# Another order of the setup's jobs and loads, and another PSUM place for the last head pair's values

**Trace summary.** How to read it: one execution, slowest core, us unless ns; L and a number is a source line. 1 busy time by engine, 2 the same in 40 slices (tenths; PEclk the granted TensorE clock), 3 DMA queues, 4 the chain that set the end, 5 groups by cost and what they waited for, 6 DMA issues and landing times.

```text
span 274.4 us, 6249 instructions; the slowest of 8 cores (269.5 to 274.4 us)
## 1 busy us (share of the span) xinstructions
PE 251.7 (92%) x2422; PEld 205.9 (75%) x2422; DVE 195.6 (71%) x379; ACT 187.7 (68%) x234; POOL 165.2 (60%) x147
## 2 busy tenths in 40 slices
PE   1599799998999999999999999999999999999992
PEld 0159679887777778887888788788878877877881
DVE  3469766998695379567967896796579468917754
ACT  2259585554767776788677777767786778679750
POOL 2057701123498777976797779778767977790001
PEclk9999799999999999999999999999999999999998
DMA  6687732250003001200300030003000000000000
GB/s 135 171 254 222 230 74 76 80 163 0 0 4 84 3 1 43 47 0 4 84 3 2 1 87 0 2 13 74 3 0 4 0 2 1 4 3 0 2 0 19
DMA packets 17548, 12.99 MB, mean 47 GB/s; under 512 B 10040, under 2 KB 14912, under 8 KB 17520
## 3 DMA queue, kind: packets, MB, share of 16 engines
q1 hardware_dynamic: 14688, 12.31, 16.7%
q10 hardware_dynamic: 2832, 0.29, 1.1%
HBM read 12.38 MB, written 0.20 MB: 46 GB/s over the span
## 4 chain that ended last, share of the span: by engine, by line
PE 67%; DVE 12%; issue 6%; ACT 5%; DMA 5%; POOL 4%; ACTq 1%; DVEq 0%; POOLq 0%
PE CT L643 23%; PE ST L615 14%; PE DB L689 7%; PE DB L672 5%; PE ST L620 4%; PE CT L559 4%; ACT PR L867 4%; DMA emb_s<-in_emb 3%; DVE mx L1110 3%; POOL xe L386 2%; DVE ST L1139 2%; DVE W1S L1154 2%; DMA MR<-nm 1%; DVE K L1154 1%; PE DB L444 1%
## 5 line engine op out<-in xcount | busy, mean ns | idle before, releaser
L423 POOL TENSOR_TENSOR PL<-PR,PH 128x512 fp32r<-128x512 f32 x112 | 142.4, 1298 | 40.5 <-ACT PH L874 39.9
L867 ACT ACTIVATE PR<-ST 128x1024 f32<-128x1024 f32 x60 | 61.6, 1027 | 41.5 <-DVE ST L1139 27.7
L1110 DVE TENSOR_REDUCE mx<-DB 128x4 f32<-128x1024 f32 x56 | 67.8, 1222 | 8.4 <-PE DB L672 7.2
L874 ACT ACTIVATE PH<-PR 128x1024 fp32r<-128x1024 f32 x64 | 67.9, 1060 | 6.3 <-ACT PR L867 0.4
L643 PE MATMUL CT<-PH,xh 64*128 64x512 f32 x256 | 51.1, 395 | 0.5 <-DVE ctx_s L1161 0.5
L643 PE MATMUL CT<-PH,xl 64*128 64x512 f32 x256 | 50.3, 389 | 0.0
L643 PE MATMUL CT<-PL,xh 64*128 64x512 f32 x256 | 50.1, 388 | 0.0
L615 PE MATMUL ST<-Qh,K 64*128 64x256 f32 x368 | 38.4, 287 | 2.5 <-ACT PR L867 1.3
L615 PEld LDWEIGHTS ST<-Qh,K 64*128 64x128 f32 x368 | 30.1, 185 | 9.8 <-ACT PR L867 6.1
L392 POOL TENSOR_TENSOR W1S<-W,W1S 128x512 fp32r<-128x512 f32 x6 | 7.8, 1298 | 39.9 <-ACT W1S L805 39.9
L1139 DVE TENSOR_TENSOR ST<-ST,edge 128x180 f32<-128x180 f32 x15 | 5.2, 350 | 33.0 <-PE ST L620 33.0
(11 more groups left out here) (208 smaller groups left out, 448.2 us busy)
## 6 DMA issues: line engine op xcount, KB each, us to landing
W<-in_w SPq DMA_DIRECT2D x16, 256.0 KB, 4.0
tab<-bias_by_distance SPq DMA_DIRECT2D x8, 384.0 KB, 3.3
edge<-bias_by_distance SPq DMA_DIRECT2D x16, 90.0 KB, 3.4
xe<-in_x SPq DMA_DIRECT2D x2, 512.0 KB, 8.0
PR<-in_wqT SPq DMA_DIRECT2D x1, 512.0 KB, 8.8
PR<-in_wkT SPq DMA_DIRECT2D x1, 512.0 KB, 7.0
PR<-in_wvT SPq DMA_DIRECT2D x1, 512.0 KB, 4.6
PR<-in_wo SPq DMA_DIRECT2D x1, 512.0 KB, 4.7
```

Source lines behind the costliest of these rows:

```text
L423: nc.gpsimd.tensor_tensor(PL[:, n % RS, :, h, :], PR[:, n % RP, :, h, :], raw(PH[:, n % RS, :, h, :]), ALU.subtract).then_inc(lo_done, 1)
L867: nc.scalar.activation(PR[:, n % RP, :, :, :].rearrange("p i h q -> p h i q"), score_place(n)[:, :].rearrange("p (h i q) -> p h i q", i=2, ...
L874: nc.scalar.activation(PH[:, n % RS, :, :, :], PR[:, n % RP, :, :, :], ACT.Copy).then_inc(hi_done, 1)
L1110: nc.vector.reduce_max(mx[:, :, t, 2 * c:2 * c + 2], place_of("max", j, g)[:, :].rearrange("p (h s k) -> p h s k", h=2, s=2), AX).then_inc ...
```

**Timings so far.**

- time, median of 3: 275.14 us (274.39 to 275.33)
- the profiled execution's own time: 276.4 us
- span of its slowest core: 274.4 us (cores 269.5 to 274.4)
- TensorE matmuls busy: 251.7 us, 92% of the span
- VectorE, ScalarE, GpSimd busy: 195.6, 187.7, 165.2 us
- chain that ended last: TensorE's share: 67%

**Computes.**

```python
xn = layernorm(x)
q, k, v = xn @ Wq, xn @ Wk, xn @ Wv                  # 16 heads
scores = einsum("bhqd,bhkd->bhqk", q, k) + bias       # bias: rel_bias_emb by distance bucket
s = (softmax(scores) @ v, heads joined) @ Wo
logits = xn @ Wr + br                                 # top 2 of 8 experts, softmax of the two
h = relu(xn @ W1[e] + b1[e]);  y_e = h @ W2[e] + b2[e]
out = x + s * silu(sum over e of gate_e * y_e)
```

**Modification.** Three things are done. The order of the jobs on all four engines in the setup is another: the bias products come ahead of the own tokens, the low part of expert 0's weights is made by VectorE instead of GpSimd, the marks are the first setup job of GpSimd, the token splits and some others lie elsewhere. The loads are in another order: ScalarE's queue issues only the embedding, and the rest goes through SyncE's queue. And a table gives each job its PSUM place (0 is ST, 1 and 2 are DB0 and DB1, 3 is CT); for the jobs up to the last pair it comes to the places of before. In the last pair the values are summed in DB1, and the output products of the last two pairs go to CT. The wait before a job in a place follows from the job that had it before.

```diff
--- before.py
+++ after.py
@@ -82,26 +82,26 @@
 
 
 TENSOR_ORDER = jobs(
-    "warm.0 xq.0 warm.1 u.0 warm.2 warm.3 u.1 a.0 up.0 a.1 route.0 q.0 x.0 down.0 up.1 a.2 a.3 x.1 x.2 k.0 up.2 q.1 "
-    "b.0 m.0 k.1 x.3 up.3 k.2 k.3 m.1 down.1 b.1 down.2 up.4 m.2 m.3 m.4 down.3 m.5 gt.0 m.6 up.5 m.7 m.8 m.9 "
-    "down.4 m.10 q.2 m.11 down.5 m.12 m.13 q.3 up.6 m.14 m.15 k.4 up.7 k.5 down.6")
+    "warm.0 u.0 xq.0 warm.1 u.1 warm.2 a.0 up.0 a.1 x.0 warm.3 route.0 q.0 down.0 a.2 a.3 x.1 up.1 x.2 k.0 q.1 up.2 "
+    "b.0 m.0 x.3 k.1 up.3 k.2 k.3 m.1 down.1 b.1 down.2 m.2 up.4 m.3 m.4 down.3 m.5 gt.0 m.6 up.5 m.7 m.8 m.9 "
+    "down.4 m.10 q.2 m.11 down.5 m.12 m.13 q.3 up.6 m.14 k.4 m.15 up.7 k.5 down.6")
 SCALAR_ORDER = jobs(
-    "own.0 xq.0 w.0 u.0 stats.0 u.1 norm.0 a.0 stats.1 hidden.0 a.1 w.1 x.0 padded.0 q.0 exp.0 w.2 a.2 a.3 w.3 x.1 "
-    "x.2 k.0 hidden.1 q.1 b.0 b.1 w.4 k.1 xh.0 x.3 hidden.2 k.2 k.3 b.2 hidden.3 b.3 w.5 xh.1 gt.0 hidden.4 "
-    "hidden.5 w.6 q.2 q.3 w.7 hidden.6 xh.2 k.4 xh.3 hidden.7 k.5 row.0")
+    "own.0 w.0 u.0 xq.0 stats.0 a.0 u.1 norm.0 stats.1 hidden.0 a.1 padded.0 w.1 x.0 q.0 exp.0 w.2 xh.0 a.2 a.3 x.1 "
+    "w.3 x.2 k.0 hidden.1 q.1 b.0 b.1 x.3 k.1 w.4 k.2 k.3 hidden.2 b.2 b.3 hidden.3 w.5 gt.0 hidden.4 w.6 hidden.5 "
+    "w.7 q.2 xh.1 q.3 hidden.6 k.4 xh.2 row.0 k.5 hidden.7 xh.3")
 VECTOR_ORDER = jobs(
-    "own.0 xq.0 stats.0 scale.0 stats.1 a_low.0 scale.1 shift.0 norm.3 a_low.1 x_low.0 q_low.0 compare.0 a_low.2 "
-    "a_low.3 lift.0 x_low.1 x_low.2 k_low.0 q_low.1 pick.0 w_low.3 m_max.0 k_low.1 x_low.3 sum.0 k_low.2 k_low.3 "
-    "m_max.1 sum.1 w_low.4 sum.2 xh_low.0 m_max.2 m_max.3 m_max.4 sum.3 m_max.5 m_max.6 m_max.7 m_max.8 m_max.9 "
-    "sum.4 m_max.10 q_low.2 m_max.11 sum.5 m_max.12 m_max.13 q_low.3 m_max.14 m_max.15 combine.0 xh_low.1 k_low.4 "
-    "k_low.5 sum.6")
+    "own.0 xq.0 w_low.0 stats.0 scale.0 stats.1 a_low.0 scale.1 shift.0 norm.3 a_low.1 x_low.0 q_low.0 compare.0 "
+    "a_low.2 a_low.3 x_low.1 x_low.2 k_low.0 lift.0 q_low.1 pick.0 w_low.3 m_max.0 sum.0 x_low.3 k_low.1 w_low.4 "
+    "k_low.2 k_low.3 sum.1 m_max.1 sum.2 m_max.2 w_low.5 m_max.3 m_max.4 sum.3 m_max.5 m_max.6 m_max.7 m_max.8 "
+    "m_max.9 sum.4 m_max.10 q_low.2 m_max.11 sum.5 m_max.12 m_max.13 q_low.3 m_max.14 m_max.15 combine.0 k_low.4 "
+    "k_low.5 xh_low.1 sum.6")
 POOL_ORDER = jobs(
-    "w_low.0 norm.1 w_low.1 norm.2 marks.0 w_low.2 v.0 w_low.5 w_low.6 w_low.7 xh_low.2 xh_low.3")
+    "marks.0 norm.1 w_low.1 norm.2 w_low.2 v.0 w_low.6 w_low.7 xh_low.2 xh_low.3 xh_low.0")
 SCALAR_LOADS = jobs(
-    "ident.0 diffs.0 b1.0 emb.0")
+    "emb.0")
 LOAD_ORDER = jobs(
-    "x_own.0 router.0 x.0 w1.0 router_bias.0 b2.0 x.1 q.0 far.0 w1.1 w1.2 k.0 w2.0 store.0 w1.3 v.0 o.0 w1.4 "
-    "tables.0 w2.1 w2.2 w1.5 w2.3 tables.1 w2.4 w2.5 w2.6 w1.6 w2.7 w1.7 tables.2 row.0")
+    "x_own.0 diffs.0 ident.0 w1.0 x.0 q.0 x.1 far.0 b1.0 router_bias.0 router.0 w1.1 w2.0 w1.2 store.0 k.0 w2.1 "
+    "w2.2 v.0 w1.3 o.0 tables.0 w2.3 w1.4 tables.1 w1.5 w2.4 w1.6 w2.5 w2.6 w1.7 w2.7 tables.2 row.0 b2.0")
 
 TENSOR_STEPS = [[jobs(slot) for slot in step.split("|")] for step in (
     "||max.0", "max.1|keys_first.1|keys_second.1 max.2", "||max.3", "max.4||max.5",
@@ -148,8 +148,32 @@
     return g > 0
 
 
-TWO_BANK_JOBS = [(kind, i, g) for g in range(NPAIR) for slots in (TENSOR_STEPS if g else FIRST_TENSOR_STEPS) for slot in slots for kind, i in slot
-                 if kind in ("max", "keys_first", "out_first") and exists(kind, i, g)]
+FIRST_PLACES = "010210210201201200"
+PAIR_PLACES = "0102120102102012010"
+LAST_PLACES = "010103101"
+
+
+def two_bank_jobs():
+
+
+    order = []
+    for g in range(NPAIR):
+        steps = TENSOR_STEPS if g else FIRST_TENSOR_STEPS
+        jobs_of_pair = [job for s in range(STEPS) for job in [("score", s)] + [job for slot in steps[s] for job in slot]
+                        if job[0] in ("score", "max", "keys_first") or job == ("out_first", 0) and g]
+        if g + 1 == NPAIR:
+            jobs_of_pair = [job for job in jobs_of_pair if job[0] in ("score", "out_first")]
+        places = FIRST_PLACES if g == 0 else LAST_PLACES if g + 1 == NPAIR else PAIR_PLACES
+        swap = {0: 0, 1: 2, 2: 1, 3: 3} if g and g % 2 == 0 else {0: 0, 1: 1, 2: 2, 3: 3}
+        order += [(kind, i, g, swap[int(place)]) for (kind, i), place in zip(jobs_of_pair, places, strict=True)
+                  if kind == "score" or exists(kind, i, g)]
+    return order + [("out_first", 0, NPAIR, FINAL_PLACE)]
+
+
+FINAL_PLACE = 3
+TWO_BANK_JOBS = two_bank_jobs()
+PLACE_OF = {job[:3]: job[3] for job in TWO_BANK_JOBS}
+PREVIOUS = {job[:3]: ([None] + [other[:3] for other in TWO_BANK_JOBS[:k] if other[3] == job[3]])[-1] for k, job in enumerate(TWO_BANK_JOBS)}
 
 
 def raw(ap):
@@ -261,8 +285,10 @@
         ctx_lower, ctx_saved, o_read, acc_ready = (s_(n) for n in ("ctx_lower", "ctx_saved", "o_read", "acc_ready"))
         res_ready = [s_(f"res_ready{t}") for t in range(QT)]
 
-        place_of = lambda *job: DB[TWO_BANK_JOBS.index(job) % 2]
-        out_place = lambda g: place_of("out_first", 0, g + 1) if g + 1 < NPAIR else DB[len(TWO_BANK_JOBS) % 2]
+        PLACES = [ST, *DB, CT]
+        context = lambda g: CT if g + 1 < NPAIR else DB[1]
+        place_of = lambda *job: PLACES[PLACE_OF[job]]
+        out_place = lambda g: place_of("out_first", 0, g + 1)
 
         tile_of = lambda ap, t: ap.rearrange("p (h q) -> p h q", h=2)[:, :, t * P:(t + 1) * P]
 
@@ -276,7 +302,7 @@
 
         def score_place(n):
 
-            return DB[len(TWO_BANK_JOBS) % 2] if n > LAST_PAIR and (n - LAST_PAIR) % 2 else ST
+            return place_of("score", n % STEPS, n // STEPS)
 
         def wait_low_parts(engine, n, tile=1):
 
@@ -595,19 +621,12 @@
 
 
                     g, s = divmod(n, STEPS)
-                    if n > LAST_PAIR:
-                        pe.wait_ge(exp_done, n - 1)
-                        if n == LAST_PAIR + 1:
-                            pe.wait_ge(mx_done, NCHUNK + (NPAIR - 1) * NCOUPLE)
-                    elif n:
-                        pe.wait_ge(exp_done, n)
-                    else:
-                        pe.wait_ge(h_ready, (E - 1) * NJ)
+                    place = free_place("score", s, g)
+                    if n == 0:
                         pe.wait_ge(lift_ready, 2)
                     if s % (STEPS // 2) == 0:
                         pe.wait_ge(kl_saved, g * NC + s // 2 + 2)
                     hi, lo = KEYS[g % 2][2 * s // STEPS]
-                    place = score_place(n)
                     for k, (keys, qs) in enumerate(((hi, Qh), (hi, Ql), (lo, Qh))):
                         for i in range(2):
                             tile = slice((2 * s + i) % STEPS * P, ((2 * s + i) % STEPS + 1) * P)
@@ -627,7 +646,11 @@
                     g, s = divmod(n, STEPS)
                     if i == 0:
                         if s == 0:
-                            if g:
+                            if g + 1 == NPAIR:
+                                pe.wait_ge(mx_done, NCHUNK + (NPAIR - 1) * NCOUPLE)
+                                pe.wait_ge(kl_saved, NPAIR * NC)
+                                pe.wait_ge(o_read, 2 * (NPAIR - 2))
+                            elif g:
                                 pe.wait_ge(ctx_saved, g)
                             else:
                                 pe.wait_ge(y_read, len(SHARES))
@@ -640,7 +663,7 @@
                     hi, lo = (part[:, n % RS, i, :, :].rearrange("p h q -> p (h q)") for part in (PH, PL))
                     for k, (tokens_, ps_) in enumerate(((xh, hi), (xh, lo), (xl, hi))):
                         for r in range(2):
-                            last = nc.tensor.matmul(CT[:, r * CH:(r + 1) * CH], tokens_[lane(r), t, :], ps_[lane(r), :],
+                            last = nc.tensor.matmul(context(g)[:, r * CH:(r + 1) * CH], tokens_[lane(r), t, :], ps_[lane(r), :],
                                                     start=t == k == 0, stop=t == NT - 1 and k == 2)
                             if i and k == 2:
                                 last.then_inc(pv_done[r], 1)
@@ -648,12 +671,14 @@
                 def free_place(*job):
 
 
-                    k = TWO_BANK_JOBS.index(job)
-                    if k == 1:
-                        pe.wait_ge(h_ready, E * NJ)
-                    if k >= 2:
-                        kind, i, g = TWO_BANK_JOBS[k - 2]
-                        if kind == "max":
+                    if PREVIOUS[job] is None:
+                        if PLACE_OF[job] in (0, 2):
+                            pe.wait_ge(h_ready, (E - 1 if PLACE_OF[job] == 0 else E) * NJ)
+                    else:
+                        kind, i, g = PREVIOUS[job]
+                        if kind == "score":
+                            pe.wait_ge(exp_done, g * STEPS + i + 1)
+                        elif kind == "max":
                             pe.wait_ge(mx_done, NCHUNK + g * NCOUPLE + i + 1)
```

(11 more changed lines are left out.)

**Outcome.** New time over old: 0.988, so faster.

The kernel with the change takes 271.30 us (median of 10 executions, 270.62 to 272.89); the kernel before took 274.61 us beside it (274.04 to 275.35). The ratio is 0.988, with a 95% interval of 0.986 to 0.990: 3.3 us less. The forecast was 270.4 us, 4.7 us less (its terms add up to 4.8). In the profiled execution (271.23 us) the slowest core spans 269.6 us.

A forecast was written before the change was run, and what follows sets the result against it. TensorE was taken to set the pace from the setup's end to the last pair; 2.8 + 0.6 + 1.4 = 4.8 us, from 275.14 to 270.4 us, range 267.8 to 273.4.

The forecast's parts named there:

- The first step: Setup, 24 to 36 us: GpSimd reaches the third expert's subtraction earlier; of 4.0 us idle and low clock, 2.8 come back.
- The clock's part: Setup, 30 to 36 us: TensorE at a granted clock of 0.72, said to cost about 1.7 us.
- The second step: Setup's end: a 1.36 us token subtraction moves behind the last key subtractions, ScalarE issues the row before copying last keys; 0.6 us.
- The third step: Last pair: values go to the maxima's place and no longer wait for the context's copy and sum; 1.4 us of idle TensorE.
- The way to the other side: Setup: expert's copy behind padded queries, marks wait for a load, GpSimd chain 3 us later; 277 us; chance of slower 0.06.

**Why the direction was right, one reason wrong and one term twice too large.**

**The main cause.** The gain is that TensorE starts its setup work sooner, because the embedding and the query weights are there sooner and its order makes use of it. In the kernel before, the two products that make the bias by distance stood in TensorE's order ahead of the first transposition of query weights (the first turn), and they waited for the embedding, which landed between 7.6 and 11.5 us depending on the core. With the change the embedding has landed by 3.1 us, the bias products start at 4.9 us on the mean of the cores instead of 9.2, the query weights are loaded ahead of half of the tokens and land at 12.0 us instead of 13.9, and the first turn starts at 12.0 us instead of 14.8. From the first turn to the first scores the way is as long as before (49.1 and 49.2 us), so the head start arrives there: 61.1 us instead of 64.0.

What shows it is a pair of kernels with the new job orders that differ only in their loads. With the early loads as before, the first turn was at 15.2 us and the kernel took 275.18 us beside 275.37; with all the new loads it was at 12.1 us, and the kernel took 271.48 us beside 275.29 (the last pair as before in both). The new loads without the new jobs gave 0.9 us by the ratio (274.00 us beside 275.29): TensorE's old order still put the bias products behind others (first turn at 13.1 us, 1.7 us sooner), and only 0.6 us of that reached the first scores. The new jobs with all the old loads cost 5.9 us (281.22 us beside 275.29), because the last expert's weights came late; with only the late half of the loads moved too the time was back at 275.18 us. The embedding and the query weights weren't tried apart. The landings put a bound on it: with the query weights landing at 13.9 us as before, an early embedding alone could have brought the turn forward by 1.0 us at most. Which of the job orders' changes are needed wasn't tried apart either.

**The first step, 2.8 us back from idle time and a low clock between 24 and 36 us, had the size by luck and the reason wrong.** The forecast took GpSimd's subtraction for the third expert as what TensorE waited for there, because it ended at 30.53 us and the matmuls began at 30.58. The longer wait of that stretch was another one, for VectorE's low key weights, which stand behind fifteen small comparisons. Core 0 before:

```profile
28.91 0.63 PE L528 MATMUL DB<-ident,xe 128*128 128x128 f32 x4 [1.74 <-DVE WKTl L987]
```

With the change the third expert's subtraction did end 1.8 us sooner (26.7 us on the mean, 28.4 before), but the stretch didn't shrink: from the first turn to the first maxima it took 18.5 us before and 19.0 after, idle time having moved ahead to 16 to 24 us. What moved was its start. With only GpSimd's order changed and its first subtraction given to VectorE, the third subtraction ended at 27.8 us on core 0, and the kernel became 2.2 us slower (277.47 us beside 275.29): on four cores VectorE was held up while GpSimd subtracted, and TensorE waited 3.8 to 4.5 us for the key weights. On the other four that wait fell to 0.7 to 0.85 us, so what an earlier GpSimd is worth by itself stays open. The forecast named the 9.28 us of the embedding's load, from issue to landing, as a wait of the bias products, but gave it no term of its own. TensorE itself stood for 2.99 us of it on core 0, and what counted was that the first turn stood behind.

**The clock's part, 1.7 us in that sum, was too large.** Before, the granted clock fell on four of eight cores (between 24 and 36 us), after on none. With constant products put into the idle stretch of the kernel before no core dipped either, and the time went from 275.37 to 274.64 us, ratio 0.999 (0.996 to 1.002). The stretch from the first turn to the first maxima became 0.7 us shorter on the mean of the cores. With the new jobs and the early loads of before no core dipped, and the time stayed at 275.18 us. So the dip is a side effect of the idle time and at most a small part of the result.

**The second step, 0.6 us at the setup's end, came out at 0.5 us, by luck.** From the last maxima but one to the first scores 6.6 us became 6.1. The forecast counted a token subtraction of VectorE (1.36 us) moved away, less a copy of keys now behind the issue of the row on ScalarE. These two together did not gain: from the end of the row's maxima to the scores 3.1 us became 3.5, as VectorE's last key subtraction, behind which the scores start in both kernels, now waits for that copy. What gained was a thing that the forecast left out: VectorE's addition of the far bias to the maxima, on the way to the row, took 0.9 us longer before, because GpSimd ran a subtraction beside it. Before, core 0:

```profile
62.02 2.52 POOL L398 TENSOR_TENSOR xl<-xe,xh 128x508 fp32r<-128x508 f32 x2 [0.68 <-ACT xh L838]
...
62.27 1.11 DVE L1118 TENSOR_TENSOR mxb<-mx,far 128x32 f32<-128x32 f32 x1
...
65.60 0.68 DVE L1017 TENSOR_TENSOR K<-CT,K 128x512 fp32r<-128x512 f32 x1
```

After, core 0:

```profile
57.65 0.21 DVE L1142 TENSOR_TENSOR mxb<-mx,far 128x32 f32<-128x32 f32 x1
...
57.79 1.28 POOL L424 TENSOR_TENSOR xl<-xe,xh 128x508 fp32r<-128x508 f32 x1 [6.01 <-ACT xh L862]
...
60.25 0.69 DVE L1041 TENSOR_TENSOR K<-CT,K 128x512 fp32r<-128x512 f32 x1 [1.57 <-ACT K L818]
```

**The third step, 1.4 us from the last pair's values no longer waiting for the context, was twice too large.** The forecast took the whole gap between two pieces of values in the chain of waits (250.86 to 252.26 us), as if TensorE stood. It didn't: it ran the next step's scores in that gap, and was idle for 0.48 us. The timeline of TensorE in the kernel before:

```profile
250.69 0.40 PE L615 MATMUL DB<-Qh,K 64*128 64x256 f32 x4
250.93 0.40 PE L615 MATMUL DB<-Ql,K 64*128 64x256 f32 x4
251.16 0.40 PE L615 MATMUL DB<-Qh,K 64*128 64x256 f32 x4
251.40 0.39 PE L620 MATMUL DB<-MR,LIFT 64*128 64x512 f32 x2
252.26 0.50 PE L643 MATMUL CT<-PH,xh 64*128 64x512 f32 x2 [0.48 <-DVE ctx_s L1161]
```

Measured on every core, the last pair is 0.75 us shorter; with the last pair's values back in their old place it was as long as before. That term accounts for about half of the 1.4 us by which the forecast gain (4.7) passed the measured one (3.3). Most of the rest is that 2.4 us and not 2.8 had reached the last maxima but one, and that the kernel's end became 0.2 us longer; why the end did isn't known.

**The way to the other side that the forecast named** was a GpSimd chain 3 us later, with TensorE idle for longer at the low clock, and 277 us. It did not come up with the change, where that chain was sooner. About that time, 277.47 us, came up when GpSimd's order was changed and its first subtraction given to VectorE, with TensorE idle for longer at a low clock on four cores; but GpSimd's chain was sooner there too, and VectorE's was the late one.

**What to carry to other kernels.**

A chain that names an engine at the end of a wait tells who came last there, not what a reordering of that engine gives: look for the first place in the order where the bottleneck engine stands behind a late load, and move the load and the job together, as one without the other gave a quarter, nothing, or a loss of 5.9 us. And a gap between two pieces of one kind of work in the chain isn't idle time: read the bracket in the engine's timeline (0.48 us, not 1.4; the change gave 0.75) before putting a price on a wait.

**What the runs showed of the hardware that I had not expected.**

VectorE's small operations can stand still while GpSimd subtracts one tile from another. The 128 x 32 addition of the maxima's bias took 1.09 to 1.11 us on all eight cores before, and 0.21 or 0.22 us on all eight after, where GpSimd's subtraction starts only at its end. In the kernel with GpSimd's order changed and the first subtraction on VectorE, one comparison of the fifteen took 1.875 us, beside a median of 0.165 us, while a GpSimd subtraction of 1.93 us ran. Each operation held like this ended 0.02 to 0.07 us behind GpSimd's subtraction. The Trainium skill says why in "SBUF — State Buffer", section "Who interferes with whom": a VectorE instruction with two SBUF inputs contends with a GpSimd instruction that reads SBUF, over ports that one of them holds alone. These numbers agree with it: the time lost is what was left of GpSimd's instruction, whatever the size of VectorE's. In one thing the measurement differs from it: beside GpSimd's normalisation of tokens, which reads SBUF too (0.8 us each), the same comparisons took 0.17 us in the median and 0.41 at most, so not every GpSimd instruction that reads SBUF held them. And on three cores of that kernel a one-input comparison of VectorE (128 x 16, 0.17 us on core 1) was held for 1.55 to 1.63 us by the same subtraction.

The record of the granted clock does not show the slow start. It reads 1.00 up to 24 us in both the profile before and the one after, while the first first-layer matmuls of an expert on core 0 after the change followed each other at 0.21 us from 13.9 to 15.6 us and at 0.12 us from then on, in one group of equal matmuls. On core 0 before, the same matmuls still followed at 0.21 us at 20 us. Later in the kernel before, between 31 and 33 us, 0.21 us was their step where the record read 0.50, the lower of the clock's two levels (1.2 and 2.4 GHz).
